# Attention with a running search for the row maximum: how PSUM is divided between the score tiles and the row products

### What does this kernel compute?

```python
q, k, v = ...                       # 16 heads, head dimension 8, 1024 queries, 6404 keys
s = einsum("hqd,hkd->hqk", q, k) * scale + mask
p = softmax(s, axis=-1)             # with the row maximum taken off
out = x + tanh(gate) * (einsum("hqk,hkd->hqd", p, v) @ wo + bo)
```

### What does the change do?

PSUM is divided in another way. The row products get two tiles of two banks: both fills of a head pair (heads in partitions 0 to 53 and 64 to 117) go into one tile and are counted once, and VectorE reduces both with one instruction that writes two maxima. The scores get three single banks in place of two two-bank tiles: ScalarE takes the exponential of one head at a time (512 columns), and PE may make the two scores of a head pair once the first of the two before them has been taken out. The copy of the turned queries is split in the same way. TensorE's order in a tile was: first row pair, sums of the tile before, other row pairs, scores of the next tile for both head pairs. It becomes: second head pair's scores of this tile, sums of the tile before, first head pair's scores of the next tile, all row pairs.

```diff
-        score = [m.ps(f"score{i}", [P, 2, QC]) for i in range(2)]
+        score = [m.ps(f"score{i}", [P, QC]) for i in range(3)]
         acc = m.ps("acc", [P, QC])
-        row = [m.ps(f"row{i}", [P, QC]) for i in range(3)]
+        row = [m.ps(f"row{i}", [P, 2, QC]) for i in range(2)]
...
         def bank_use(pair_fill, tile):
-            return pair_fill + heads_before(tile)
+            return pair_fill // 2 + heads_before(tile)

-        def slot_use(tile, pair):
+        def slot_use(tile, j):
             u, k = tile // KT, tile % KT
-            return 2 * tile + pair + 1 + u + (1 if k > TURN_AT and u + 1 < UNITS else 0)
+            return G * tile + j + 2 * (1 + u + (1 if k > TURN_AT and u + 1 < UNITS else 0))
...
                     if use >= 2:
                         pe.wait_ge(reduced, use - 1)
                     for half in range(2):
...
-                        pe.matmul(row[(use + half) % 3][:, 0:CW], qn[u % 2][rows, pair, i * P:(i + 1) * P],
-                                  kg[u // NQC % 2][rows, pair, c * CW:(c + 1) * CW], start=True,
-                                  stop=True).then_inc(filled, 1)
+                        last = pe.matmul(row[use % 2][:, half, 0:CW], qn[u % 2][rows, pair, i * P:(i + 1) * P],
+                                         kg[u // NQC % 2][rows, pair, c * CW:(c + 1) * CW], start=True, stop=True)
+                    last.then_inc(filled, 1)

             def scores(tile, pair):
                 u, k = tile // KT, tile % KT
-                use = slot_use(tile, pair)
-                if k == 0:
-                    pe.wait_ge(slot_out, turn_use(u) + 1)
+                use = slot_use(tile, 2 * pair)
+                if k == 0 and pair == 0:
+                    pe.wait_ge(slot_out, turn_use(u) + 2)
                 if use >= 2:
                     pe.wait_ge(slot_out, use - 1)
                 for half in range(2):
                     rows = slice(64 * half, 64 * half + ROWS)
-                    last = pe.matmul(score[use % 2][:, half, :], kg[u // NQC % 2][rows, pair, k * P:(k + 1) * P],
-                                     qb[u % 2][rows, pair, :], start=True, stop=True)
-                last.then_inc(scored, 1)
+                    pe.matmul(score[(use + half) % 3][:, :], kg[u // NQC % 2][rows, pair, k * P:(k + 1) * P],
+                              qb[u % 2][rows, pair, :], start=True, stop=True).then_inc(scored, 1)
...
-            for pair in range(2):
-                scores(0, pair)
+            scores(0, 0)
             for tile in range(UNITS * KT):
                 u, k = tile // KT, tile % KT
+                scores(tile, 1)
                 if k == TURN_AT and u + 1 < UNITS:
                     turn(u + 1)
                 if k == HEADS_AT and u:
                     heads(u - 1)
-                pairs = row_pairs(tile)
-                row_fills(tile, pairs[:1])
                 if tile:
                     sums(tile - 1)
-                row_fills(tile, pairs[1:])
                 if tile + 1 < UNITS * KT:
-                    for pair in range(2):
-                        scores(tile + 1, pair)
+                    scores(tile + 1, 0)
+                row_fills(tile, row_pairs(tile))
...
-                for pair in range(2):
-                    use = slot_use(tile, pair)
+                for j in range(G):
+                    use = slot_use(tile, j)
                     act.wait_ge(scored, use + 1)
                     if tile >= PROBS:
                         act.wait_ge(summed, tile - PROBS + 1)
-                    act.activation(prob[tile % PROBS][:, pair, :, :], score[use % 2][:, :, :], ACT.Exp).then_inc(slot_out, 1)
+                    act.activation(prob[tile % PROBS][:, j // 2, j % 2, :], score[use % 3][:, :],
+                                   ACT.Exp).then_inc(slot_out, 1)
...
-                    for half in range(2):
-                        u, item, c = (n + half) // FILLS, (n + half) % FILLS // (2 * NC), (n + half) % (2 * NC) // 2
-                        use = bank_use(n, tile) + half
-                        dve.wait_ge(filled, use + 1)
-                        dve.tensor_reduce(partial[:, u % 2, 2 * item + half, c:c + 1], row[use % 3][:, 0:CW], AX,
-                                          ALU.max).then_inc(reduced, 1)
+                    u, item, c = n // FILLS, n % FILLS // (2 * NC), n % (2 * NC) // 2
+                    use = bank_use(n, tile)
+                    dve.wait_ge(filled, use + 1)
+                    dve.tensor_reduce(partial[:, u % 2, 2 * item:2 * item + 2, c], row[use % 2][:, :, 0:CW], AX,
+                                      ALU.max).then_inc(reduced, 1)
```

More of the change, by code:

```diff
@@ L851, in bank_use @@
         def bank_use(pair_fill, tile):
-            return pair_fill + heads_before(tile)
-        def slot_use(tile, pair):
+            return pair_fill // 2 + heads_before(tile)
+        def slot_use(tile, j):
             u, k = tile // KT, tile % KT
-            return 2 * tile + pair + 1 + u + (1 if k > TURN_AT and u + 1 < UNITS else 0)
+            return G * tile + j + 2 * (1 + u + (1 if k > TURN_AT and u + 1 < UNITS else 0))
         def turn_use(u):
-            return 0 if u == 0 else slot_use((u - 1) * KT + TURN_AT, 1) + 1
+            return 0 if u == 0 else slot_use((u - 1) * KT + TURN_AT, G - 1) + 1
         @block.sync
@@ L881, in _ @@
             for u in range(UNITS - 2):
-                sp.wait_ge(scored, turn_use(u) + 1)
+                sp.wait_ge(scored, turn_use(u) + 2)
                 load_queries(u + 2)
@@ L930, in sums @@
                     pe.wait_ge(ob_ready, u)
-                pe.wait_ge(slot_out, slot_use(tile, 1) + 1)
+                pe.wait_ge(slot_out, slot_use(tile, G - 1) + 1)
                 for j in range(G):
@@ L944, in turn @@
                 for pair in range(2):
-                    pe.matmul(score[use % 2][:, pair, :], identb[:, :], qn[u % 2][:, pair, :], start=True, stop=False)
+                    slot = score[(use + pair) % 3]
+                    pe.matmul(slot[:, :], identb[:, :], qn[u % 2][:, pair, :], start=True, stop=False)
                     for i in range(QT):
-                        last = pe.matmul(score[use % 2][:, pair, i * P:(i + 1) * P],
+                        last = pe.matmul(slot[:, i * P:(i + 1) * P],
                                          place[:, pair * QT + i, :, :].rearrange("p s r -> p (s r)"), identb[:, :],
                                          start=False, stop=(i == QT - 1))
-                last.then_inc(scored, 1)
+                    last.then_inc(scored, 1)
             def heads(u):
@@ L956, in heads @@
                 pe.wait_ge(ob_ready, u + 1)
-                pe.wait_ge(reduced, use - 2)
+                pe.wait_ge(reduced, use - 1)
                 for i in range(QT):
-                    last = pe.transpose(row[use % 3][:, i * P:(i + 1) * P], ob[:, i * P:(i + 1) * P], ident[:, :])
+                    last = pe.transpose(row[use % 2][:, 0, i * P:(i + 1) * P], ob[:, i * P:(i + 1) * P], ident[:, :])
                 last.then_inc(filled, 1)
@@ L993, in exponentials @@
                         act.wait_ge(summed, tile - PROBS + 1)
-                    act.activation(prob[tile % PROBS][:, pair, :, :], score[use % 2][:, :, :], ACT.Exp).then_inc(slot_out, 1)
+                    act.activation(prob[tile % PROBS][:, j // 2, j % 2, :], score[use % 3][:, :],
+                                   ACT.Exp).then_inc(slot_out, 1)
             def keep_queries(u):
                 use = turn_use(u)
-                act.wait_ge(scored, use + 1)
                 if u >= 2:
                     act.wait_ge(summed, (u - 1) * KT)
-                act.copy(qb[u % 2][:, :, :], score[use % 2][:, :, :]).then_inc(slot_out, 1)
+                for pair in range(2):
+                    act.wait_ge(scored, use + pair + 1)
+                    act.copy(qb[u % 2][:, pair, :], score[(use + pair) % 3][:, :]).then_inc(slot_out, 1)
             def keep_sums(u):
@@ L1023, in search @@
                 for n in row_pairs(tile):
-                    for half in range(2):
-                        u, item, c = (n + half) // FILLS, (n + half) % FILLS // (2 * NC), (n + half) % (2 * NC) // 2
-                        use = bank_use(n, tile) + half
-                        dve.wait_ge(filled, use + 1)
-                        dve.tensor_reduce(partial[:, u % 2, 2 * item + half, c:c + 1], row[use % 3][:, 0:CW], AX,
-                                          ALU.max).then_inc(reduced, 1)
+                    u, item, c = n // FILLS, n % FILLS // (2 * NC), n % (2 * NC) // 2
+                    use = bank_use(n, tile)
+                    dve.wait_ge(filled, use + 1)
+                    dve.tensor_reduce(partial[:, u % 2, 2 * item:2 * item + 2, c], row[use % 2][:, :, 0:CW], AX,
+                                      ALU.max).then_inc(reduced, 1)
                     if (n + 2) % FILLS == 0:
-                        place_tops(n // FILLS, bank_use(n, tile) + 2)
```

(7 more changed lines are left out.)

### Where does the old version spend its time?

The page is one execution under the profiler, slowest core; times in us unless marked ns, Lnnn a source line. Parts: engine busy times, 40 slices in busy tenths (PEclk is TensorE's granted clock), DMA queues, the critical chain, the costliest instruction groups (busy, mean ns, idle before and its releaser), DMA issues. The chain is left out here.

```text
span 8315.6 us, 101743 instructions
## 1 busy us (share of the span) xinstructions
PE 5812.3 (70%) x35301; PEld 1727.6 (21%) x35301; DVE 6817.8 (82%) x14058; ACT 4916.7 (59%) x5921; POOL 754.5 (9%) x394
## 2 busy tenths in 40 slices
PE   5588887568888555543554777767788884788887
PEld 2111112111111111110110111134444441111113
DVE  5999992599996499999997999966665666999953
ACT  3277776147778455543554999954455550677782
POOL 1000000000000000000000000054544450000000
PEclk8699999679999655555556999988988995899998
DMA  7100000300000000000002000000000002000001
GB/s 220 32 2 17 17 1 26 91 3 16 14 4 1 20 8 12 8 8 4 10 7 48 16 14 5 2 29 14 14 9 14 11 4 57 3 16 17 2 1 46
DMA packets 112250, 174.94 MB, mean 21 GB/s; under 512 B 14817, under 2 KB 94726, under 8 KB 106751
## 3 DMA queue, kind: packets, MB, share of 16 engines
q1 hardware_dynamic: 111774, 168.91, 8.0%
HBM read 125.66 MB, written 43.21 MB: 20 GB/s over the span
## 5 line engine op out<-in xcount | busy, mean ns | idle before, releaser
L1028 DVE TENSOR_REDUCE a_partial<-a_row 128x1 f32<-128x494 f32 x4992 | 3024.2, 665 | 169.4 <-PE a_row L908 101.5
L994 ACT ACTIVATE a_prob<-a_score 128x1024 f32<-128x1024 f32 x2448 | 2360.5, 1021 | 608.9 <-PE a_score L921 608.6
L908 PE MATMUL a_row<-a_kg,a_qn 54*128 54x494 bf16 x4992 | 1029.4, 409 | 717.9 <-DVE a_partial L1028 661.7
L933 PE MATMUL a_acc<-a_prob,a_v_all 128*9 128x512 f32 x9792 | 1282.9, 596 | 1.7 <-ACT a_prob L994 1.4
L517 ACT COPY m_rows<-m_score 128x1536 f32<-128x1536 f32 (+1 forms) x640 | 760.8, 1250 | 848.0 <-DVE m_edge L568 672.8
L576 DVE MAX8 m_cand<-m_rows 128x8 f32<-128x192 f32 x4352 | 1213.9, 332 | 13.7 <-ACT m_rows L517 13.7
L496 PE MATMUL m_score<-m_kb,m_qb 54*128 54x512 bf16 (+1 forms) x1664 | 766.1, 608 | 415.8 <-ACT m_rows L517 349.7
L798 DVE SCALAR_TENSOR_TENSOR a_prob<-a_score,a_prob 128x1024 f32<-128x1024 f32 x816 | 924.7, 1209 | 38.9 <-ACT a_prob L774 38.9
L774 ACT ACTIVATE a_prob<-a_score,a_lower 128x1024 f32<-128x1024 f32 x816 | 865.2, 1110 | 86.3 <-PE a_score L715 35.1
L921 PE MATMUL a_score<-a_qb,a_kg 54*128 54x512 bf16 x4896 | 762.5, 380 | 34.7 <-ACT a_prob L994 20.8
L908 PEld LDWEIGHTS a_row<-a_kg,a_qn 54*128 54x128 bf16 x4992 | 243.3, 94 | 2311.8 <-DVE a_partial L1028 2209.8
(11 more groups left out here) (305 smaller groups left out, 5815.0 us busy)
## 6 DMA issues: line engine op xcount, KB each, us to landing
kst<-kv_parts SPq DMA_DIRECT2D x48, 384.0 KB, 3.9
a_kg<-kst SPq DMA_DIRECT2D x60, 306.0 KB
vst<-kv_va SPq DMA_DIRECT2D x48, 288.0 KB, 4.2
e_cb<-comb SPq DMA_DIRECT2D x25, 512.0 KB
a_kg<-kst SPq DMA_DIRECT2D x60, 204.0 KB
a_v_all<-vst SPq DMA_DIRECT2D x3, 3672.0 KB
qst<-q_parts SPq DMA_DIRECT2D x24, 256.0 KB
a_kg<-kst SPq DMA_DIRECT2D x60, 102.0 KB
```

Of the source, the lines that this page charges most:

```text
L908: pe.matmul(row[(use + half) % 3][:, 0:CW], qn[u % 2][rows, pair, i * P:(i + 1) * P], kg[u // NQC % 2][rows, pair, c * CW:(c + 1) * CW], s ...
L933: last = pe.matmul(acc[32 * j:32 * j + VW, :], v_all[:, k, u // NQC * G + j, :], prob[tile % PROBS][:, j // 2, j % 2, :], start=(k == 0), ...
L994: act.activation(prob[tile % PROBS][:, pair, :, :], score[use % 2][:, :, :], ACT.Exp).then_inc(slot_out, 1)
L1028: dve.tensor_reduce(partial[:, u % 2, 2 * item + half, c:c + 1], row[use % 3][:, 0:CW], AX, ALU.max).then_inc(reduced, 1)
```

### How long did it take before?

| | before |
|---|---|
| median of 3 runs | 8316.77 us (8315.55 to 8317.08) |
| profiled execution's own time | 8317.42 us |
| span of the profile | 8315.6 us |
| PE (TensorE matmul) busy | 5812.3 us, 70% |
| VectorE (DVE) busy | 6817.8 us, 82% |
| ScalarE (ACT) busy | 4916.7 us, 59% |
| row maxima, L1028 | 4992 operations, 3024.2 us |
| exponentials, L994 | 2448 operations, 2360.5 us |
| value sums, L933 | 9792 matmuls, 1282.9 us |
| row products, L908 | 4992 matmuls, 1029.4 us |
| scores, L921 | 4896 matmuls, 762.5 us |

### What was expected?

VectorE bounds the kernel before; after the change a 2.36 us loop through PE sets the tile. Per layer, gains of 35 and 10 us less 13 lost net 32, 96 for three layers: 8,220 us, range 8,115 to 8,345.

### Faster or slower?

New time over old: 0.9938, so faster.

The changed kernel takes 8265.3 us (8264.14 to 8267.8) against 8316.92 us before: ratio 0.9938, 95% interval 0.9921 to 0.9956, so it is faster by 0.6%, 51.6 us. The forecast was 8,220 us, 97 us faster.

The account below looks back on a forecast made before the run.

Parts of the forecast that it names:

- the loop that it named: Attention tiles after the change: scores, exponential, value sums, semaphores and second scores through PE, together 2.36 us, set the tile.
- VectorE sets the pace: 603 ns for each maximum, 4.08 of them in a tile.: Three attention layers, kernel before: row maxima fill 385.7 of 400 us on VectorE, about 2.46 us a tile.
- A maximum over 988 elements takes about 1,180 ns.: Joined maximum on VectorE: about 1,180 ns, a pitch near 1,120 ns against 1,206 for two single ones.
- VectorE alone would come to 2.29 us; a loop of scores 0.38, exponential 0.60, semaphores 0.1, second scores 0.3 and value sums 0.98 makes 2.36 and sets the tile.: Tile after the change: the loop through PE, 2.36 us, slightly above VectorE's 2.29, was expected to set it.
- The two terms that were guessed: In the loop through PE, by estimate: 0.1 us for the semaphores and 0.3 for the second scores.
- About 352 tiles gain 0.10 us each, 35 us a layer.: Tiles with maxima in each attention layer: about 352 gain 0.10 us each, 35 us.
- The pairs ahead of the loop gain 0.086 us each, 10 us a layer.: Ahead of the loop in each layer: 114 pairs gain 0.086 us each, 10 us.
- The last unit goes from 2.1 to 2.35 us a tile and loses 13 us a layer.: Last unit, 51 tiles without maxima: from 2.1 to about 2.35 us a tile, a loss of 13 us.
- The 2.1: Last unit, kernel before: 2.1 us a tile, with ScalarE busy 184.4 of 208 us with 196 operations.
- The strongest way to a slower kernel: row fills that wait for VectorE hold back the scores.: In the tile: ScalarE then runs dry on shallower banks, 2.55 us a tile, about 8,420 us; slower given 0.16.

### Why was the prediction right in direction and in the loop that it named, and put the gain at nearly twice its size?

The kernel became faster by 51.6 us (8316.92 to 8265.3); the forecast was 97. The time lay in the range, and the mechanism that was named for the loop is the one that sets it. The main cause of the measured outcome: with two row tiles of two banks each, the search for the maxima is no longer held up by its buffers. That gives 23.3 us a layer ahead of the loop, to which the joined maximum adds 7.3, and it lets an ordinary tile fall from 2.439 to 2.374 us, 18.2 us a layer. The scores' half of the change (single banks, exponentials of half the size, another order on TensorE) takes 22.2 us a layer of this back in the tiles without row work, and the tiles around the turns and unit starts lose 11.0 more.

- **"VectorE sets the pace: 603 ns for each maximum, 4.08 of them in a tile."** Near in size, not right in mechanism. In an ordinary tile of the kernel before, three maxima started 0.58 or 0.59 us after the one before and the fourth 0.69 us after it; at 0.58 throughout, the tile would take 2.32 us, and it took 2.44. What closes the sum is a loop of TensorE:

```profile
7313.74 0.38 PE L908 MATMUL a_row<-a_kg,a_qn 54*128 54x494 bf16 x2 [0.33 <-DVE a_partial L1028]
...
7314.05 1.05 PE L933 MATMUL a_acc<-a_prob,a_v_all 128*9 128x512 f32 x8
...
7315.03 0.38 PE L908 MATMUL a_row<-a_kg,a_qn 54*128 54x494 bf16 x2
...
7315.25 0.59 PE L921 MATMUL a_score<-a_qb,a_kg 54*128 54x512 bf16 x4
...
7316.18 0.38 PE L908 MATMUL a_row<-a_kg,a_qn 54*128 54x494 bf16 x2 [0.33 <-DVE a_partial L1028]
```

```profile
7315.45 0.67 DVE L1028 TENSOR_REDUCE a_partial<-a_row 128x1 f32<-128x494 f32 x1
```

  The second pair of row products stands behind the value sums and starts 1.29 us after the first; the next pair needs the bank whose maximum ends at 7316.12 and starts 1.15 us after the second. The round from row products to maximum and back sets the one part, the value sums in the order of TensorE the other: together 2.44 us, the tile. This is read from the timeline; no run changed the kernel before to test it.
- **"A maximum over 988 elements takes about 1,180 ns."** Right: 1,182. The Trainium skill, "Vector Engine (DVE) Microarchitecture Reference", section 5.2, puts built-in one- and two-source operations, back to back, at 1.0417 ns a column and about 75 ns an instruction. By estimate from that page it makes 590 ns for 494 columns and 1,104 for 988. The traces agree: ahead of the loop four joined maxima span 4.46 us and six single ones 3.56, which is a pitch of 1.09 and 0.58 us from start to start.
- **"VectorE alone would come to 2.29 us; a loop of scores 0.38, exponential 0.60, semaphores 0.1, second scores 0.3 and value sums 0.98 makes 2.36 and sets the tile."** The loop is right in kind and size: 2.374 us, made of 1.08 us (scores to scores, past one exponential) and 1.29 us (scores and value sums). The two terms that were guessed came out too: 0.10 us for the semaphores (0.42 from the scores to the exponential, less their 0.38, and 0.06 behind it) and 0.32 for the second scores. The loop is shown four ways. The tile is 2.374 us with two pairs of maxima in it and with none. Taking the maxima by two instructions in place of one leaves an ordinary tile at 2.374. Halving the exponentials (594 to 381 ns) brings the tiles without maxima to 2.161, 0.213 less, with all of TensorE's work in place. Halving the value sums brings ordinary tiles to 2.186, with all of ScalarE's work in place. So neither VectorE nor the throughput of either of the other engines sets it, but the sum of times round the loop. The joined maximum, the most visible part of the change, buys nothing in an ordinary tile. It pays outside: with the maxima taken one by one the kernel took 8296.04 us, and the profiled span was 27.9 us longer, more than half of the net gain.
- **"About 352 tiles gain 0.10 us each, 35 us a layer."** Too much. The tile before was taken as 603 ns times 4.08, about 2.46 us; its ordinary period in the trace was 2.439. The ordinary tiles gained 0.065 us each, 18.2 us in 279 tiles, and 21 around those with three pairs another 2.3. The rest was not a gain but a loss of 11.0 us, in the first three tiles and tiles 46 to 50 of the units. The tile with the turn costs most: in six of the seven units that have one it took 5.25 to 6.85 us, where the kernel before spent 4.07, and the seven together 39.7 us in place of 28.0. In the timeline of a turn PE, ScalarE and the row fills follow each other where they overlapped before. Why one turn takes 5.25 us and another 6.85, and how the loss divides between the new order and the shallower banks, was not tried. The sum priced no tile but the ordinary one.
- **"The pairs ahead of the loop gain 0.086 us each, 10 us a layer."** The term that was most wrong: 30.6 us. It took the maxima's pitch in the loop for a stretch that has another limit. There the granted clock was 0.50, the lower of TensorE's two levels (1.2 GHz), and two row products took 0.59 us in place of 0.38. With three banks the next pair can't start until the first bank of the pair before is reduced: 0.59 for the row products, 0.66 for the maximum and 0.1 for the hand-over make 1.35 us a pair, above the two maxima (1.16). The kernel before shows it in its timeline of that stretch:

```profile
259.60 0.59 PE L908 MATMUL a_row<-a_kg,a_qn 54*128 54x494 bf16 x2 [0.77 <-DVE a_partial L1028]
...
260.96 0.59 PE L908 MATMUL a_row<-a_kg,a_qn 54*128 54x494 bf16 x2 [0.77 <-DVE a_partial L1028]
```

  Two tiles of two banks remove this wait. With them, and the maxima still taken one by one, the stretch took 135.6 us; with the joined maximum 128.3; before, 158.9. So buffers gave 23.3 us and the longer instruction 7.3.
- **"The last unit goes from 2.1 to 2.35 us a tile and loses 13 us a layer."** The tile after was right (2.374), the one before wrong: its tiles without maxima took 1.863 us, ScalarE's pace with two exponentials of 1,024 columns. The 2.1 came from a window (ScalarE 184.4 us busy with 196 operations in 208 us) that began before the last maximum and ended with idle time. The stretch after the last maximum lost 26.9 us (105.8 to 132.7). Only 5.5 of these are the fixed cost of smaller exponentials: the kernel before with its exponentials split in two takes 111.3 us there. The other 21.4 came with the three single banks and TensorE's order with them.
- **"The strongest way to a slower kernel: row fills that wait for VectorE hold back the scores."** It did not happen in the ordinary tiles of the changed kernel, but it did in some of those that carry more work. The last row products ahead of a turn:

```profile
7292.03 0.38 PE L908 MATMUL a_row<-a_kg,a_qn 54*128 54x494 bf16 x2 [1.33 <-DVE a_partial L1026]
...
7292.25 0.38 PE L921 MATMUL a_score<-a_qb,a_kg 54*128 54x512 bf16 x2
7292.66 1.08 ACT L991 ACTIVATE a_prob<-a_score 128x512 f32<-128x512 f32 x2 [1.05 <-PE a_score L921]
```

  PE waits 1.33 us for a row tile with the scores behind it, and ScalarE stands idle for 1.05. With the scores' three banks and the new order, and three single row banks as before, every ordinary tile does so: it takes 2.867 us and the kernel 8910.69, ratio 1.0715. There the second pair of row products waits 0.76 us with PE idle, and the scores stand behind it.

That the time lay in the range is in part luck, as errors partly cancelled: a layer was given 20.6 us too little gain ahead of the loop, 21 too much in the loop (35 against 13.7 from the first exponential to the last maximum of the first layer) and 14 too little loss in the last unit.

### What carries over to other kernels?

When PSUM is divided anew, price each loop through an engine and back (write, hand over, read, hand over, and what stands between in the queue) beside each engine's own work: the longest sum sets the period, and shortening an instruction that lies outside it buys nothing. Do this for each stage of the kernel by itself: the round through the three row banks took 1.15 us where TensorE ran at its full clock, no more than two maxima (1.16), and 1.36 where it ran at half, 0.2 us a pair more than they. And take the period of a stage from the distance between two like instructions in the timeline, not from a busy time over a window that may hold two stages.

### What did the runs show of the hardware?

With half of the value sums left out, the last unit ran at a granted clock of 0.53, mostly the lower of TensorE's two levels (1.2 GHz), and its tile grew to 2.807 us, although PE had less to do. The clock was still 1.00 when the row products had ended, with PE busy 6.3 of 10 us, and fell in the next 10 us (length, then PE, PEld (weight loads), DVE, ACT and POOL busy; then the granted clock):

```profile
7690.00:7700.00 10.00, 6.29 (x58) 1.93 (x58) 0.36 (x2) 9.41 (x19) 0.00 (x0) 1.00 0.00 1
7700.00:7710.00 10.00, 7.41 (x40) 1.72 (x40) 0.55 (x2) 7.05 (x14) 0.00 (x0) 0.54 0.01 2
```

In the changed kernel's last unit PE was busy 87.8 of 123 us, and the clock stayed at 1.00:

```profile
7932.00:8055.00 123.00, 87.83 (x632) 16.64 (x629) 0.55 (x2) 111.14 (x207) 0.00 (x0) 1.00 0.00 1
```

So taking work from TensorE can cost time. The busy share behind the fall (108 of 144 us) is no measure of the work, as matmuls at the lower clock last longer.

Splitting an exponential of 1,024 columns out of PSUM in two cost little: in the tiles without row work of the kernel before, four of 512 in place of two of 1,024 made the tile 0.096 us longer (1.863 to 1.959).
